# A delta stage whose softplus runs one chunk behind its matmuls, with PSUM emptied by a ScalarE copy

## The diff under test

The 16 banks of a chunk are copied by ScalarE to a bf16 buffer in SBUF (`dpre_sb`, one of two). The elementwise work of a chunk (`emit_softplus`) is emitted one chunk later, behind the matmuls and copies of the next chunk, and after the loop for the last. It adds the bias inside the clamp and inside the maximum, so five elementwise instructions for a tile become four, all on SBUF. The weight jobs go behind the first stage's chunks alone, 7 a chunk in place of 5.

```diff
-            drain_w0(5)
+            drain_w0(7)
...
+        WB.reset()
...
-        dpre = [WK.a([128, TC], F32) for _ in range(2)]
+        dpre_sb = [WK.a([128, NJ, TC], BF16), WB.a([128, NJ, TC], BF16)]
...
+        def emit_softplus(c):
...
+            for jo in range(NJ):
+                jp = jo % 2
+                em.emit("vector", lambda h, jp=jp, jo=jo, dsb=dsb:
+                        h.tensor_scalar(dm[jp][:], dsb[:, jo, :],
+                                        prmv(P_DTB + jo), 43.0,
+                                        ALU.add, ALU.min),
+                        reads=[f"dpre{cp}.{jo}", "prm"], writes=[f"dm{jp}"])
...
+                # Exp (dm to dm) and Ln (dm to dl) on ScalarE, as before
...
+                em.emit("vector", lambda h, jp=jp, jo=jo, dsb=dsb:
+                        h.scalar_tensor_tensor(
+                            dout[jp][:], dsb[:, jo, :], prmv(P_DTB + jo),
+                            dl[jp][:], ALU.add, ALU.max),
...
+                # store of dout, wv = uc * dout on VectorE, store of wv, as before
...
                 em.emit("tensor", mmfn, reads=["wdt"] + uc_keys,
                         writes=[f"bank{bk}"])
-                em.emit("vector", lambda h, bk=bk, jp=jp, jo=jo:
-                        h.tensor_scalar(dpre[jp][:], bankf(bk),
-                                        prmv(P_DTB + jo), None, ALU.add),
-                em.emit("vector", lambda h, jp=jp: h.tensor_scalar(
-                    dm[jp][:], dpre[jp][:], 43.0, None, ALU.min),
...
-                em.emit("vector", lambda h, jp=jp: h.tensor_tensor(
-                    dout[jp][:], dpre[jp][:], dl[jp][:], ALU.max),
...
-            drain_w0(5)
+                em.emit("scalar", lambda h, jo=jo, bk=bk, dsb=dsb:
+                        h.activation(dsb[:, jo, :], bankf(bk), AF.Copy),
+                        reads=[f"bank{bk}"], writes=[f"dpre{cp}.{jo}"])
+            if c > 0:
+                emit_softplus(c - 1)
+        emit_softplus(NC - 1)
```

More of the change, by code:

```diff
@@ L454, in build_program @@
         upv_keys = [f"upv{j}" for j in range(NJ)]
+        def emit_softplus(c):
+            t0 = c * TC
+            cp = c % 2
+            uc = uc2[cp]
+            dsb = dpre_sb[cp]
+            for jo in range(NJ):
[5 more added lines that the diff above has]
+                        reads=[f"dpre{cp}.{jo}", "prm"], writes=[f"dm{jp}"])
+                em.emit("scalar", lambda h, jp=jp: h.activation(
+                    dm[jp][:], dm[jp][:], AF.Exp),
+                    reads=[f"dm{jp}"], writes=[f"dm{jp}"])
+                em.emit("scalar", lambda h, jp=jp: h.activation(
+                    dl[jp][:], dm[jp][:], AF.Ln, bias=cl(C_ONE)),
+                    reads=[f"dm{jp}", f"c{C_ONE}"], writes=[f"dl{jp}"])
+                em.emit("vector", lambda h, jp=jp, jo=jo, dsb=dsb:
+                        h.scalar_tensor_tensor(
+                            dout[jp][:], dsb[:, jo, :], prmv(P_DTB + jo),
+                            dl[jp][:], ALU.add, ALU.max),
+                        reads=[f"dpre{cp}.{jo}", "prm", f"dl{jp}"],
+                        writes=[f"dout{jp}"])
+                em.dma("scalar", d_sp[:, jo, t0:t0 + TC], dout[jp][:],
+                       reads=[f"dout{jp}"], writes=[f"dsp{c}.{jo}"],
+                       stream=f"dsp{jp}")
+                em.emit("vector", lambda h, jp=jp, jo=jo, uc=uc:
+                        h.tensor_tensor(wv[jp][:], uc[:, jo, :],
+                                        dout[jp][:], ALU.mult),
+                        reads=[f"uc{cp}.{jo}", f"dout{jp}"],
+                        writes=[f"wv{jp}"])
+                em.dma("scalar", w_sp[:, jo, t0:t0 + TC], wv[jp][:],
+                       reads=[f"wv{jp}"], writes=[f"wsp{c}.{jo}"],
+                       stream=f"wsp{jp}")
         for c in range(NC):
@@ L514, in build_program @@
                 bk = jo % 4
-                jp = jo % 2
                 def mmfn(h, jo=jo, bk=bk, uc=uc):
@@ L525, in build_program @@
                         writes=[f"bank{bk}"])
-                em.emit("vector", lambda h, bk=bk, jp=jp, jo=jo:
-                        h.tensor_scalar(dpre[jp][:], bankf(bk),
-                                        prmv(P_DTB + jo), None, ALU.add),
-                        reads=[f"bank{bk}", "prm"], writes=[f"dpre{jp}"])
-                em.emit("vector", lambda h, jp=jp: h.tensor_scalar(
-                    dm[jp][:], dpre[jp][:], 43.0, None, ALU.min),
[L532 to L538, removed]
-                em.emit("vector", lambda h, jp=jp: h.tensor_tensor(
-                    dout[jp][:], dpre[jp][:], dl[jp][:], ALU.max),
[L541 to L552, removed]
-            drain_w0(5)
+                em.emit("scalar", lambda h, jo=jo, bk=bk, dsb=dsb:
[4 more added lines that the diff above has]
+        emit_softplus(NC - 1)
         em.fence()
```

## The computation

```python
u, z = jnp.split(xn @ in_proj_w, 2, axis=-1)        # 2048 channels each
uc = depthwise_conv(swapaxes(u), conv_w, 4 taps, causal) + conv_b
u = silu(swapaxes(uc))
Bm = (u @ x_proj_w)[..., 16:]
delta = softplus(u @ dt_proj_w + dt_proj_b)          # 2048 x 2048 matmul
h[t] = h[t-1] * exp(delta[t] * A) + (u[t] * delta[t]) * Bm[t]   # 16 states per channel
y = (h.sum(states) + u * D_param) * silu(z)
s = y @ out_proj_w + residual
out = x + s * silu(tanh(xn0 @ W1 @ W2 @ W3 + bias))
```

## The kernel as it stood

| | |
|---|---|
| time, median of 2 runs | 8631.44 us (8582.22 and 8680.66) |
| profiled execution, its time | 8588.45 us |
| its span, slowest core | 8586.9 us (other cores from 8489.7) |
| second stage: VectorE busy, 2400 to 2600 us | 84.10 of 200 us |
| second stage: ScalarE busy, same stretch | 36.38 of 200 us |
| second stage: TensorE matmul busy, same stretch | 64.62 of 200 us |
| delta matmuls (L519), whole stage | 2048, 485.7 us busy |
| L475, VectorE three-operand op on a bf16 and an f32 tile of 512 | mean 752 ns |
| L470, VectorE tensor_scalar, bf16 in, f32 out, 512 | mean 486 ns |
| L422, ScalarE copy of a PSUM bank to bf16 | 0.60 us |
| first stage: PE ends a chunk, the next chunk's x lands | 540.5 and 569.8 us; 1175.2 and 1195.7 us |

### Its profile

One profiled execution on the slowest core, in us unless ns is written; L12 is line 12 of the kernel. 1 busy time (PEld: TensorE's weight loads), 2 busy tenths in 40 slices (PEclk: granted clock), 3 DMA queues, 4 the chain that ended last, 5 costly groups with the idle time before them and its releaser, 6 DMA issues.

```text
span 8586.9 us, 37387 instructions; the slowest of 8 cores (8489.7 to 8586.9 us)
## 1 busy us (share of the span) xinstructions
PE 2789.1 (32%) x9728; PEld 1020.5 (12%) x9728; DVE 5205.5 (61%) x2734; ACT 1808.9 (21%) x1683; POOL 3246.0 (38%) x524
## 2 busy tenths in 40 slices
PE   3346343322333322222222222222222222236666
PEld 1112121111111100000000000000000000013333
DVE  2232332333333468989898989899999999910000
ACT  3222221111111122222222222222222222211111
POOL 0000000000000055444475444899999999910000
PEclk9566666666666665555555555555555555568888
DMA  3321213444444320000000000200000000023332
GB/s 124 111 86 62 93 58 100 77 77 84 63 61 62 53 96 25 22 22 19 25 22 22 22 22 12 72 22 22 29 15 29 22 22 29 3 71 108 108 93 84
DMA packets 368734, 461.20 MB, mean 54 GB/s; under 512 B 149904, under 2 KB 297744, under 8 KB 360208
## 3 DMA queue, kind: packets, MB, share of 16 engines
q1 hardware_dynamic: 222352, 280.51, 10.6%
q10 hardware_dynamic: 146176, 178.31, 9.8%
HBM read 280.48 MB, written 178.26 MB: 53 GB/s over the span
## 4 chain that ended last, share of the span: by engine, by line
DVE 38%; PE 14%; DMA 14%; issue 13%; POOL 10%; ACT 6%; ACTq 4%; SPq 1%; DVEq 1%; POOLq 0%
DVE work L608 27%; POOL work L599 9%; PE psf L413 6%; PE psf L707 4%; ACTq L102 4%; DMA work<-wf_out 3%; DMA bmrep_sp<-bsb 2%; DMA d_sp<-work 2%; DVE work L475 1%; DVE work L485 1%; DVE work L480 1%; ACT work L536 1%; PE psf L688 1%; ACT work L489 1%; DVE work L539 1%
## 5 line engine op out<-in xcount | busy, mean ns | idle before, releaser
L599 POOL TENSOR_TENSOR work<-work,wrega 128x2048 bf16<-128x2048 bf16 x512 | 3182.6, 6238 | 4349.0 <-issue 3108.8
L621 PE MATMUL psf<-work,idb 128*128 128x512 bf16 x2048 | 955.0, 620 | 3480.7 <-DVE hstt L614 1748.3
L608 DVE TENSOR_TENSOR_SCAN work<-wregb,hstt,work 128x2048 bf16<-128x2048 f32 x128 | 1038.2, 8150 | 0.0
L608 DVE TENSOR_TENSOR_SCAN work<-work 128x2048 bf16<-128x2048 f32 x128 | 972.1, 7595 | 97.8 <-ACT wregb L595 46.4
L608 DVE TENSOR_TENSOR_SCAN work<-wregb,work 128x2048 bf16<-128x2048 f32 x128 | 1023.6, 7996 | 11.6 <-issue 0.9
L595 ACT ACTIVATE work<-work,aneg 128x2048 f32<-128x2048 f32 x256 | 508.5, 1998 | 2241.8 <-DVE work L639 1263.2
L608 DVE TENSOR_TENSOR_SCAN work<-work,hstt 128x2048 bf16<-128x2048 f32 x128 | 933.5, 7332 | 46.5 <-ACT work L595 41.5
L595 ACT ACTIVATE wregb<-work,aneg 128x2048 f32<-128x2048 f32 x256 | 508.5, 1998 | 1203.1 <-DVE work L608 1189.6
L621 PEld LDWEIGHTS psf<-work,idb 128*128 128x128 bf16 x2048 | 221.1, 126 | 4213.3 <-issue 4213.3
L519 PE MATMUL psf<-work,wrega 128*128 128x512 bf16 x2048 | 485.7, 395 | 455.4 <-DVE work L527 454.7
L413 PE MATMUL psf<-work,wrega 128*128 128x512 bf16 x2048 | 533.4, 433 | 0.0
(11 more groups left out here) (60 smaller groups left out, 2299.8 us busy)
## 6 DMA issues: line engine op xcount, KB each, us to landing
work<-x_tm SPq DMA_DIRECT2D x64, 512.0 KB, 5.4
d_sp<-work ACTq DMA_DIRECT2D x128, 256.0 KB, 2.1
work<-d_sp SPq DMA_DIRECT2D x32, 1024.0 KB, 4.6
work<-wf_out SPq DMA_DIRECT2D x64, 512.0 KB, 4.1
wregb<-w_in SPq DMA_DIRECT2D x16, 1024.0 KB, 5.6
wregb<-w_dt SPq DMA_DIRECT2D x16, 1024.0 KB, 8.1
sz_sp<-work ACTq DMA_DIRECT2D x128, 128.0 KB, 1.7
up_sp<-work ACTq DMA_DIRECT2D x8, 2048.0 KB, 12.0
```

The lines of the kernel that those rows point to most:

```text
L599: h.tensor_tensor(pbf[sp][:], wj[jp][:], brep[:, s, :], ALU.mult),
L608: h.tensor_tensor_scan(hb[hp][:], dab[sp][:], pbf[sp][:], init, ALU.mult, ALU.add),
L621: ins = h.matmul(bankf(q), idb[:], hb[hp][:, q * 512:(q + 1) * 512], start=(s == 0), stop=False)
```

## Expected

It took each second-stage chunk as a serial chain in which matmuls, once hidden, add to softplus: +265 us, plus net +20 us for weight jobs. 8587 + 285 = 8872 us; predicted 8870 us, range 8790 to 8960.

## Timing with the edit

The kernel now needs 2.7% more time.

| | before | after |
|---|---|---|
| time, median of all its runs | 8587.75 us (10 runs, 8513.78 to 8680.66) | 8768.82 us (11 runs, 8758.04 to 8910.98) |
| spans of the 8 cores, profiled execution | 8489.7 to 8586.9 us | 8736.3 to 8758.9 us |
| first scan instruction, core 1 | 3114.49 us | 3287.42 us |
| first scan instruction, core 7 before, core 1 after | 3023.02 us | 3287.42 us |

The changed kernel takes 1.0268 times as long, 95% interval 1.0209 to 1.0327; this ratio leaves out slow runs, such as the one of 8910.98 us, in which one of the chip's two dies ran much longer than the other at a lower granted clock, and the medians of all runs stand at 1.021. The forecast was 8870 us, with 8790 to 8960: the direction was right, and the median lies 21 us under the range.

A forecast was written before the change was run, and what follows sets the result against it.

The forecast's parts named there:

- The chunk: Second stage, from the Bm stores' end: 108 us where about 75 were needed, +33 us, for eight chunks +265 us.
- 46 + 1.3 + 61 = 108 us: Second stage, after the stores: twelve matmul groups with last copy 46 us, softplus 61 us a chunk; 1.3 is not explained.
- The weight jobs: Removal from second stage gives about 55 us, 16 more in the first cost about 75 us; net +20 us.
- The gain: Second stage: early chunks take 218.5 us with weight jobs behind them against 200.7; removing the jobs gives about 55 us.
- The cost in the first stage: 16 more weight jobs cost about 75 us; five jobs delay x there by 20 to 29 us.
- The base: Whole kernel: the 8587 us from which the sum started, before 285 us was added.
- The other side: Second stage: TensorE and the other chunk's softplus overlap, 3.8 us a tile for 4.46, saving 85 us, about 8520 us.

## Afterwards

### Why the prediction was right in direction and too high in size

**The main cause of the loss.** In the changed kernel, ScalarE empties the PSUM banks, and its copies of a chunk stand in one block behind the 16 stores of Bm and ahead of the whole softplus of the previous chunk. The stores hold ScalarE 60.3 us while TensorE fills four banks and stops; then twelve groups of matmuls run for 44.1 us with VectorE idle; then softplus runs for 61 us with TensorE idle. Before, the matmuls lay hidden under the elementwise tiles. With the same instructions, but each softplus tile emitted right behind one copy, the scan began 239.6 us earlier (3047.8 against 3287.4 us, core 1; 217 to 247 us on the six cores undisturbed in both profiles) and the time was 1.0028 of the kernel before in place of 1.0268. So the order, and no instruction, carries nearly all of the loss: 239.6 of the 262.8 us that the new softplus costs on core 1. The other 23.2 us lie in the ends of the lag. The last chunk's softplus stands alone behind the loop, 63.8 us more, and the first Bm copy is 4.6 us later; the first chunk, with no softplus behind it, gives back 34.4 us, and the six chunks between 10.9 us together.

Two things have to meet for this loss, the blocks and the stores ahead of the copies. With the blocks left as they are and the 16 stores issued by SyncE, all 16 groups of matmuls ran beside the stores, a chunk fell from about 230 to 186 us, and the scan began at 2934.5 us, 353 us earlier. Either edit by itself removes the loss at the scan: with the alternating order it began 23 us behind, and with the stores on SyncE 90 us ahead of the 3024.6 us of the kernel before with its weight jobs alone moved.

**The chunk: right.** The prediction took 46 + 1.3 + 61 = 108 us from the stores' end to the next convolution, where before needed 75, so 33 us a chunk and 265 us in all. Measured were 107.3 us, and 262.8 us for the whole second stage on core 1: the scan begins at 3287.4 us with the whole change and at 3024.6 us with the weight jobs alone moved. The eight cores, each taken with itself, give 233 to 264 us, 249 in the mean, so the forecast is some 16 us too high here. The 262.8 us are spread otherwise than evenly. The first chunk has no softplus behind it and its interval is 34.1 us shorter; the next six are longer by 192.7 us together (1384.5 against 1191.8 us); behind the last Bm copy come a block of copies and two of softplus, 98.2 us more; and the first Bm copy is 6.0 us later.

**The weight jobs: net 20 us forecast, none measured.** The terms were 75 us lost in the first stage and 55 us gained in the second. With the jobs alone moved, the scan began 1.6 us later on core 1 than on core 7 of before, and the four undisturbed cores, each taken with itself, gave 13 us earlier to 10 us later: nothing clear of the scatter between cores. The gain was as forecast: the three chunks behind which five jobs had stood fell from about 217 to about 198 us each, 55 us together. The cost in the first stage was the mis-sized term: the second stage's first convolution began 61.4 us later on core 1 than on core 7 of before, and the first Bm copy 47 to 63 us later core by core, in place of 75. I charged about 4.7 us (75/16) for each of 16 additional jobs, and they took 61.4/16 = 3.8 us each or less.

**The base: the largest error.** The sum began at 8587 us, the span of the slowest core of before, as if all of it would stay. On that core the 256 matmuls of a chunk of the first stage took 65 to 69 us in seven of eight chunks, at a granted clock of 0.81, where core 7 took 57 us at 0.99. In the changed kernel's profile all cores had the short form. The slowest core of before that had it too, core 3, had a span of 8517.2 us, 70 us less than the base. From there the sum over the four cores undisturbed in both profiles is 8517.2 - 6 (jobs) + 250 (softplus) = 8761 us, and the slowest core's span was 8758.9 us. The sum of 8872 us was thus 70 us too high by the base, 26 by the jobs and 15 by the chunk.

Whether the base fails depends on the execution, and so the 21 us by which the median misses the range are in part luck. The median of before over ten runs, 8587.75 us, is the very base that was taken; its two shortest runs took 8514 and 8521 us. Of the changed kernel's eleven runs six took 8758 to 8769 us, and the other five, on whose slowest cores the mean granted clock was 0.587 to 0.598 against 0.601 to 0.603, took 8822 to 8911 us, inside the range. One more of these, and the median would have been in it. No trace of these five was kept, and why the lower clock comes in some executions and not in others is not settled.

**The other side did not come.** The strongest way to a gain that the prediction named, to about 8520 us, was that copies and softplus would let TensorE and the elementwise engines overlap, at 3.8 us a tile. The tile did fall to 3.80 us, but the overlap needs tiles of both kinds to alternate in the order of ScalarE, and in blocks behind the stores they can't. With the same instructions alternating, a tile took 4.28 us, since the 0.60 us copy stands ahead of the exponential, and the median was 8599.83 us; with the lag taken out as well it took 5.07 us, since the copy also waits behind a store that waits for VectorE.

The Trainium skill (TensorE: Matmul & The Clock Gate, the section "Architectural detail: the array is 16× 32×32, not 1× 128×128") says that the queues of ScalarE and VectorE are strict FIFO. The traces agree: with four banks full, TensorE waited 48.3 us for copies that stood behind the stores in ScalarE's order, and the same copies kept step, one each 3.45 us, when SyncE issued the stores. The Trainium skill's page DMA: Bandwidth & Descriptors, section "Issuing engines are not separate DMA queues", says that issuing from another engine saves only the sequencer's time for it, which it calls usually small. The first half is borne out (16 stores in 60.3 us from ScalarE, 57.9 us from SyncE). The second does not hold here: a chunk fell from about 230 to 186 us. The kernel makes every store of Bm wait for an earlier one of the same stream, and when ScalarE issues them, these waits stand in front of its copies.

### What to carry to other kernels

Work that is to overlap must be able to start on every engine that both kinds need. Where their instructions share an engine, let them alternate in its order: a lag of one chunk hid nothing here while the two chunks' work stood in blocks behind the stores. A copy that frees PSUM should not stand behind DMAs whose issue waits for earlier ones, nor behind a store that waits for another engine; moving those stores alone took more off a chunk (44 us) than the alternation did (34 us). Before a sum is made, compare the cores' spans: the base was worth 70 us here. Then say how much of the slowest core's lower clock the forecast takes over.

### What the runs showed of the hardware that was not expected

- The first stage's 256 matmuls of 128x512 took 57 to 58 us a chunk on core 1 of the changed kernel's profile and 65 to 69 us on core 1 of before's, in seven of eight chunks. TensorE's busy time of the first 1400 us says the same of the other cores: 516 to 523 us on all eight after; before, 590 to 596 us on cores 0, 1, 4 and 5 and 520 to 524 us on cores 2, 3, 6 and 7, two of each kind on each die. The granted clock in the long stretches of core 1 was 0.80 to 0.81, between the levels of 1.2 and 2.4 GHz, and 0.97 to 0.99, the upper level, in the short ones of core 7 before and core 1 after. In every profile that has it, the longer form came to neighbouring cores together: 0 and 1, 4 and 5 in before, and cores 4 and 5 alone in two others, with the softplus interleaved (582 us against 517 to 522 us) and with the stores on SyncE (579 against 517 to 521 us). Cores 1 and 2 of before, first 1400 us (the same columns as in the windows above):

```profile
0.00:1400.00 1400.00, 596.48 (x2560) 270.86 (x2560) 368.06 (x710) 345.90 (x555) 0.20 (x4) 0.68 0.27 92
```

```profile
0.00:1400.00 1400.00, 521.59 (x2567) 253.91 (x2568) 411.91 (x774) 357.48 (x571) 0.20 (x4) 0.72 0.28 96
```

  The Trainium skill (TensorE: Matmul & The Clock Gate, Part 1) tells of a limiter that holds a whole die at 13/16 of the clock once three of its cores run dense matmuls. The 0.81 agrees with that ratio. That it holds the whole die is not what these rows show, and eight cores running the same dense stretches did without it in the profile after.
- A small instruction in the wrong place of an order costs more than its length: a ScalarE copy of 0.60 us raised a tile from 3.80 to 4.28 us in one place and to 5.07 us in another.
